# A decoder block on eight cores: every engine's queue and the weight transfers laid out anew, with VectorE and GpSimd taken as excluding each other

## The chip, the cores and the metric

The kernel runs on the 8 cores of one Trainium2 chip. Each core computes two of the sixteen sequences, no core talks to another, and the time is the device time of the slowest core, in microseconds (us). PE is TensorE, DVE is VectorE, ACT is ScalarE, POOL is GpSimd and SP is SyncE, which here issues every DMA.

## The reference

Per sequence (128 tokens, width 256) three residual blocks follow each other, each closed by a layer norm:

```python
# 1 mixture: running softmax-like sums, then a gated MLP (w_swiglu 2048x256, w_out 256x1024)
y = sigmoid(rms(q)) * cumsum(exp(rms(k)) * v) / (cumsum(exp(rms(k))) + 1e-6)
x = layernorm(x + x + (u * silu(g)) @ w_out.T)          # u, g = y @ w_swiglu.T
# 2 attention: 16 heads on the sequence itself and 16 on ctx, 8 key heads each, head width 128
xq = fp8(ln(x) / in_scale) * in_scale                   # for q, k, v, qx
q, k, qx, kx = ln per head of (xq @ w.T or ctx @ w.T);  v, vx without
cat = softmax(q k) v , softmax(qx kx) vx                # 4096 wide
x = layernorm(x + fp8(cat / smooth) @ wproj.T * scale)
# 3 experts: the 2 best of 8 by a router, a shared W1, W2 with a rank-16 change per expert
a_e = gelu_new(x @ W1 + b1 + 2 * B1_e(A1_e x));  out = sum_e w_e * (a_e @ W2 + 2 * B2_e(A2_e a_e))
x = layernorm(x + out)
```

## The kernel before, in words

Everything is unrolled and written out by hand: each engine's block is one list of calls of small helper functions (`project(pe, ("q", 5, 0))`, `split_low(dve, ("k", 0), 1)`), and the order of the list is the order of that engine's queue. Each helper waits on semaphores for what it needs. So an engine that waits holds up all that stands behind it in its list. The last number of an item is mostly the sequence t, 0 or 1.

**Mixture.** `qkv`, the running sums (`cumulate_weights`, `cumulate_values`), `quotient`, `turn_y`; then 16 steps g (8 per sequence): `gate_up(g)` on PE, `gate(g)` (silu) on ACT, `hidden(g)` on DVE, `mix_down(g)` on PE. `mixed_add(t)`, `mixed_statistics`, a root on POOL (`mixed_root_of`) and `mixed_apply(t)` close it.

**Weights.** One list `CHUNKS` of 39 pieces goes through a ring `raw` of 13 slots of 512 KB (line 302 issues a piece; a piece waits for the use of the one 13 places ahead of it). `vec`, 165 KB of small vectors, is a transfer of its own, and `vectors(dve)` works them up for `split_high`. The weights of q, k, v and of seven of the eight proj pieces are split in two parts of reduced precision: ACT makes the high part (`split_high`), and DVE or POOL the low part in two halves (`split_low`; on POOL a q, k or v half is two instructions, lines 1345 and 1346, a proj half is one). A ring of 8 holds the split pieces; half of its slots lie over memory that the mixture used.

**Attention.** 32 projections (`project`), 24 of them with a norm per head (`head_statistics` on DVE, `head_root` on POOL, `head_shifts` on DVE, `head_apply` mostly on ACT), transposes (`turn_heads`) and a copy out (`keep_heads`, `keep_v`). 16 units n (4 heads of a sequence each, in the order `ORDER`) go through `score` (PE), `row_max` (DVE), `exponent` (ACT), `reciprocal` (DVE), `normalise` (POOL), `turn_probs` (PE), `keep_probs` (ACT, DVE), `weigh` (PE), then on DVE `cat_scale`, `cat_steps` (three instructions, lines 1562, 1565, 1569), `cat_add` (DVE or POOL) and `cat_round`, and `project_out` (PE). `add_out(t)`, `ln_statistics`, `ln_root` (POOL) and `ln_apply(t)` close it.

**Experts.** `route`, `choose`, and 16 steps j of `plain`, `base`, `change`, `down`, `expert_out` on PE with `first`, `second` on ACT, `first_part`, `mix_parts` on DVE and `second_part` on POOL.

Which instruction reads what matters below. `row_max`, `cat_scale`, `head_statistics`, `keep_*` and `head_apply` on DVE read PSUM (tiles `cum`, `region`, `turn`, `p_last`); `cat_steps`, `cat_add`, `cat_round`, `split_low`, `head_shifts`, `ln_apply` read and write SBUF only, as everything on POOL does.

Of the kernel before, what the change touches and what calls it, by code (L numbers as in the profile page):

```python
# [78 lines left out]
ROOTED = [("kx", 0, 1), ("kx", 0, 0), ("q", 0, 0), ("k", 0, 0), ("k", 1, 0), ("q", 1, 0), ("q", 2, 0), ("q", 3, 0), ("kx", 1, 0), ("q", 0,
    1), ("k", 0, 1), ("q", 1, 1), ("q", 4, 0), ("k", 1, 1), ("q", 2, 1), ("q", 7, 0), ("q", 3, 1), ("q", 5, 0), ("q", 4, 1), ("q", 6, 0),  # L80
    ("q", 5, 1), ("q", 6, 1), ("kx", 1, 1), ("q", 7, 1)]
SHIFTED = {"dve": [("kx", 0, 1), ("kx", 0, 0), ("q", 0, 0), ("k", 0, 0), ("k", 1, 0), ("q", 1, 0), ("q", 2, 0), ("q", 3, 0), ("q", 0, 1),
    ("kx", 1, 0), ("q", 1, 1), ("q", 4, 0), ("k", 1, 1), ("q", 2, 1), ("q", 7, 0), ("q", 3, 1), ("q", 4, 1), ("q", 6, 0), ("q", 5, 1),
    ("q", 6, 1), ("kx", 1, 1), ("q", 7, 1)], "pool": []}
APPLIED = {"dve": [("k", 0, 1), ("q", 5, 0)], "act": [("kx", 0, 1), ("kx", 0, 0), ("q", 0, 0), ("k", 0, 0), ("q", 1, 0), ("k", 1, 0),
    ("q", 2, 0), ("q", 3, 0), ("q", 0, 1), ("kx", 1, 0), ("q", 4, 0), ("q", 1, 1), ("k", 1, 1), ("q", 2, 1), ("q", 7, 0), ("q", 3, 1),
    ("q", 4, 1), ("q", 6, 0), ("q", 5, 1), ("q", 6, 1), ("kx", 1, 1), ("q", 7, 1)]}
# [2091 lines left out]
```

## Time and profile before

| | us |
|---|---|
| median of 3 runs | 202.12 (202.06 to 203.31) |
| the profiled execution | 201.16 |
| its span on core 5, the slowest | 199.3 (all cores 196.1 to 199.3) |
| busy on core 5: PE, DVE, ACT, POOL | 178.0, 160.5, 131.5, 100.2 |
| bytes moved per core, DMA mean | 21.12 MB, 106 GB/s |

The span runs from the first to the last instruction of the core. Its stages on core 5: mixture of sequence 0 until 32.6, of sequence 1 until 52.2, attention until 150.3 (`ln_apply` of sequence 0), experts until 197.2, then the output transfer. Times in rows are from the span's start.

### The profile page before, as it was taken

How to read it: one execution, taken by the hardware profiler on the slowest of the kernel's cores; microseconds unless marked ns; L12 is line 12 of the kernel's file. 1: busy time of each engine (PE TensorE's matmuls, PEld its weight loads, DVE VectorE, ACT ScalarE, POOL GpSimd, SP SyncE). 2: the span in 40 equal slices, each digit the busy share in tenths (PEclk: the TensorE clock that was granted, in tenths of full speed). 3: DMA queues.
4: the chain of work that ended last, by engine and by line, in shares of the span. 5: the costliest groups of instructions: out<-in, count | busy, mean ns of one | idle time of the engine just before them, and what ended most of it. 6: DMA issues, size and time to landing. Idle time of an engine off the chain costs nothing.

```text
span 199.3 us, 3820 instructions; the slowest of 8 cores (196.1 to 199.3 us)
## 1 busy us (share of the span) xinstructions
PE 178.0 (89%) x1088; PEld 147.9 (74%) x1088; DVE 160.5 (81%) x437; ACT 131.5 (66%) x387; POOL 100.2 (50%) x135
## 2 busy tenths in 40 slices
PE   5999799898999799979999995999775999999990
PEld 5664799587857487858988694888664899999980
DVE  0056597988999999999999999999995896765373
ACT  4156497858999899799899776997440433434420
POOL 3130215824486695958964779486043504412231
PEclk9999999999999999999999999999996699999999
DMA  6999992199998202810000590000000000000001
GB/s 161 276 316 301 344 275 104 38 279 275 311 312 282 88 22 90 211 54 3 0 0 2 150 266 10 3 0 0 0 2 5 0 0 3 0 0 5 0 0 53
DMA packets 6355, 21.12 MB, mean 106 GB/s; under 512 B 704, under 2 KB 1088, under 8 KB 6336
## 3 DMA queue, kind: packets, MB, share of 16 engines
q1 hardware_dynamic: 6336, 20.89, 34.5%
q8 instruction: 9, 0.15, 0.3%
q14 instruction: 10, 0.08, 0.1%
HBM read 20.62 MB, written 0.26 MB: 105 GB/s over the span
## 4 chain that ended last, share of the span: by engine, by line
DVE 38%; PE 28%; issue 15%; DMA 10%; SPq 3%; POOL 2%; ACT 2%; POOLq 0%; DVEq 0%; ACTq 0%
DMA vec<-in_vec 7%; DVE head_stats L1611 5%; PE region L547 5%; DVE fstep L1565 4%; DVE negmax L1657 3%; PE region L669 3%; DMA raw<-in_v 3%; DVE catq L1692 3%; DVE fy L1562 3%; DVE fy L1672 2%; SPq L302 2%; DVE fsum L1687 2%; PE region L683 2%; PE region L559 2%; PE turn L355 2%
## 5 line engine op out<-in xcount | busy, mean ns | idle before, releaser
L1075 ACT ACTIVATE probs<-cum,negmax 128x128 f32<-128x128 f32 x64 | 23.1, 397 | 6.5 <-DVE negmax L1657 6.5
L1338 POOL TENSOR_TENSOR head_rstd<-head_rstd,half_neg 128x4 f32<-128x4 f32 x24 | 26.2, 1091 | 2.0
L1350 POOL TENSOR_TENSOR probs<-probs,precip 128x512 f32<-128x512 f32 x16 | 17.4, 1088 | 13.7 <-DVE precip L1662 13.7
L1057 ACT ACTIVATE qn<-region,head_shift,head_rstd 128x128 f32<-128x128 f32 x48 | 18.5, 505 | 4.2 <-DVE head_shift L1619 4.2
L1372 POOL TENSOR_TENSOR part<-act,weight 128x128 f32<-128x128 f32 x16 | 7.4, 468 | 25.0 <-ACT act L1120 15.5
L547 PEld LDWEIGHTS region<-yt,raw 128*128 128x128 f32 x128 | 15.9, 191 | 4.3 <-issue 3.9
L547 PE MATMUL region<-yt,raw 128*128 128x128 f32 x128 | 16.6, 277 | 2.8 <-DVE hid L1538 2.8
L1337 POOL TENSOR_SCALAR head_rstd<-head_stats 128x4 f32<-128x4 f32 x24 | 6.8, 283 | 22.7 <-DVE head_stats L1611 22.6
L355 PE MATMUL turn<-ident,qn 128*128 128x128 f32 x96 | 14.0, 274 | 1.4 <-ACT qn L1057 1.3
L1075 ACT ACTIVATION_READ_ACCUMULATOR probs<-cum,negmax 128x1 f32 x64 | 15.1, 236 | 0.0
L355 PEld LDWEIGHTS turn<-ident,qn 128*128 128x128 f32 x96 | 11.3, 140 | 4.2 <-ACT qn L1057 2.2
L1113 ACT ACTIVATE act<-region,vec 128x128 f32<-128x128 f32 x16 | 5.9, 369 | 9.8 <-PE region L676 4.8
L1692 DVE TENSOR_TENSOR catq<-fsum,fstep 128x512 fp32r<-128x512 bf16 (+1 forms) x16 | 11.8, 737 | 0.0
L1120 ACT ACTIVATE act<-region,vec 128x128 f32<-128x128 f32 x16 | 5.7, 368 | 9.3 <-PE region L683 9.2
L1082 ACT ACTIVATE pt<-turn 128x512 f32<-128x512 f32 x14 | 8.8, 627 | 4.4 <-PE turn L355 4.4
L327 ACT ACTIVATE split_early_high<-raw,fold 128x512 fp32r<-128x512 f32 x16 | 10.8, 734 | 1.3 <-DVE vec L1531 1.0
L607 PE MATMUL cum<-pt,v_cross 128*128 128x256 f32 x32 | 9.1, 409 | 2.9 <-DVE fy L1672 2.2
L1565 DVE TENSOR_SCALAR fstep<-fy 128x512 uint16<-128x512 uint16 x20 | 10.9, 544 | 0.7
L1345 POOL TENSOR_SCALAR raw<-raw,fold 128x512 f32<-128x512 f32 x5 | 8.3, 1668 | 5.7 <-ACT split_early_high L327 5.7
L1672 DVE TENSOR_TENSOR fy<-cum,smooth_recip 128x512 bf16<-128x512 f32 x16 | 10.9, 679 | 0.4 <-PE cum L607 0.3
L1346 POOL TENSOR_TENSOR split_early_low<-raw,split_early_high 128x512 fp32r<-128x512 f32 x8 | 10.8, 1357 | 0.2
L355 PE MATMUL turn<-ident,probs 128*128 128x128 f32 x64 | 10.2, 284 | 0.8 <-POOL probs L1350 0.8
(227 smaller groups left out, 571.8 us busy)
## 6 DMA issues: line engine op xcount, KB each, us to landing
raw<-in_q SPq DMA_DIRECT2D x8, 512.0 KB, 8.0
raw<-in_proj SPq DMA_DIRECT2D x8, 512.0 KB, 6.4
raw<-in_ug SPq DMA_DIRECT2D x4, 512.0 KB, 12.2
raw<-in_w SPq DMA_DIRECT2D x4, 512.0 KB, 6.7
raw<-in_vx SPq DMA_DIRECT2D x2, 512.0 KB, 7.6
raw<-in_kx SPq DMA_DIRECT2D x2, 512.0 KB, 9.0
raw<-in_out SPq DMA_DIRECT2D x2, 512.0 KB, 15.9
raw<-in_k SPq DMA_DIRECT2D x2, 512.0 KB, 16.0
```

The lines of the kernel that those rows point to most:

```text
L327: done = act.activation(split_at(0, s)[:, cols], raw[:, n % RAW_RING, cols], ACT.Identity, scale=scale)
L355: mm = pe.transpose(turn[:, n % 2, k * P:(k + 1) * P], block, ident[:])
L547: mm = pe.matmul(p_gu[g % 2][:, m * P:(m + 1) * P], whole_weights("ug", k // 2, slice(at, at + P)), yt[:, t, c, :], start=c == 0, stop=c = ...
L1057: done = act.activation(qn[:, NORM[item] % QN_RING, h, :], heads[:, h, :], ACT.Identity, bias=head_shift[:, n, h:h + 1], scale=head_rstd[: ...
L1075: done = act.activation(probs[:, n % 2, h, :], p_score[:, h, :], ACT.Exp, bias=negmax[:, n % 2, h:h + 1], accum_out=psums[:, n % 2, h:h + 1])
L1338: pool.tensor_tensor(rstd, rstd, half_neg[:, 0:UNIT], ALU.pow).then_inc(rooted, 1)
L1346: pool.tensor_tensor(low, rows, high, ALU.subtract).then_inc(low_done["pool"], 1)
L1350: pool.tensor_tensor(probs[:, n % 2], probs[:, n % 2], precip[:, n % 2, :].unsqueeze(2).to_broadcast([P, UNIT, P]), ALU.mult).then_inc(p_n ...
L1565: dve.tensor_scalar(s.bitcast(U16), y.bitcast(U16), BF16_EXPONENT, None, ALU.bitwise_and).then_inc(done, 1)
L1611: done = dve.bn_stats(head_stats[:, n % NORM_RING, h:h + 2, :].rearrange("p h s -> p (h s)"), heads[:, h:h + 2, :].rearrange("p h d -> p d ...
L1672: dve.tensor_tensor(cy[:, n % 2].rearrange("p (h t) -> p h t", h=UNIT), p_pv, smooth_recip[:, at:at + UNIT].unsqueeze(2).to_broadcast([P, ...
L1692: dve.tensor_tensor(catq[:, n % CAT_RING].rearrange("p h t -> p (h t)"), unit_sum(n), cstep[:, n % 2], ALU.subtract).then_inc(cat_ready, 1)
```

## The change

The list of every engine is written in a new order, and some steps change their engine. Unit order (`ORDER`) stays. Counted by calls: DVE takes over 9 halves of `split_low` from POOL (of k, q, v, proj) and gives 5 to it; DVE also takes over `cat_add` of units 1, 9 and 14, so that POOL keeps 10 halves instead of 13 and one `cat_add` instead of four. Between DVE and ACT, `head_apply ("kx", 0, 1)`, four copies out and `keep_xt` 1 go to DVE, and seven copies out (two `keep_v`, four `keep_heads`, `keep_probs` 7) go to ACT. The ring of split pieces starts at its second slot, and the banks of PSUM for the projections are dealt out again. One `stay_busy` (four transposes that only keep PE occupied) between the first two `qkv` steps moves behind `cumulate_values` 0.

```diff
-CAT_SUMS = {"dve": [0, 2, 3, 4, 5, 6, 7, 8, 10, 11, 12, 15], "pool": [1, 9, 13, 14]}
+CAT_SUMS = {"dve": [0, 1, 2, 3, 4, 5, 6, 7, 8, 9, 10, 11, 12, 14, 15], "pool": [13]}
+FIRST_SLOT = 1
-LAST_OF = [max(n for n, (_, s) in enumerate(ORDER) if s == t) for t in range(SEQS)]
+LAST_OF = [UNIT_OF[PHASES - 1, t] for t in range(SEQS)]
...
-            s = number % SPLIT_RING
+            s = (number + FIRST_SLOT) % SPLIT_RING
...
-                for n in range(2, 8):
-                    load_weights(sp, n)
+                load_weights(sp, 2)
+                load_weights(sp, 3)
                 sp.dma_start(vec[:], a["vec"]).then_inc(vec_loaded, 16)
-                for n in range(8, len(CHUNKS)):
+                for n in range(4, len(CHUNKS)):
                     load_weights(sp, n)
...
                 qkv(pe, 0, 0)
-                stay_busy(pe, 4, ("ctx",))
                 qkv(pe, 1, 0)
...
                 keep_context(dve)
+                vectors(dve)
+                weigh_values(dve, 0)
                 negate(dve, 0)
...
+                load_table(act, ACT.Gelu_apprx_tanh)
                 keep_xt(act, 0)
                 keep_probs(act, 15)
-                load_table(act, ACT.Gelu_apprx_tanh)
                 keep_low(act, 0)
```

SP's queue, the first transfers, before and then now. Each `raw` row is a piece of weights.

```order
L302 DMA raw<-in_q 128x1024
L302 DMA raw<-in_vx 128x1024
L302 DMA raw<-in_ug 128x1024
L302 DMA raw<-in_kx 128x1024
L302 DMA raw<-in_ug 128x1024 x2
L492 DMA vec<-in_vec 128x330
L302 DMA raw<-in_out 128x1024
L302 DMA raw<-in_k 128x1024
```

```order
L303 DMA raw<-in_q 128x1024
L303 DMA raw<-in_vx 128x1024
L493 DMA vec<-in_vec 128x330
L303 DMA raw<-in_k 128x1024
L303 DMA raw<-in_kx 128x1024
L303 DMA raw<-in_ug 128x1024
L303 DMA raw<-in_k 128x1024
L303 DMA raw<-in_out 128x1024
L303 DMA raw<-in_ug 128x1024 x2
```

`vec` stands four pieces earlier, and the ug pieces stand behind k; the fourth ug piece is the thirteenth piece in both. Later in the list, the piece that waits for the slot of vx 0 is v 0 with v 1 behind it before, and q 3 with v 0 behind it now.

POOL's queue from `normalise` 10 to `normalise` 15 (`probs` rows), before and then now; `fsum` is a `cat_add`, `split_..._low` a proj half.

```order
L1350 TENSOR_TENSOR probs<-probs,precip 128x512 x2
L1337 TENSOR_SCALAR head_rstd<-head_stats 128x4
L1338 TENSOR_TENSOR head_rstd<-head_rstd,half_neg 128x4
L1356 TENSOR_TENSOR fsum<-fy,fstep 128x512
L1350 TENSOR_TENSOR probs<-probs,precip 128x512
L1346 TENSOR_TENSOR split_early_low<-raw,split_early_high 128x512
L1350 TENSOR_TENSOR probs<-probs,precip 128x512
L1346 TENSOR_TENSOR split_early_low<-raw,split_early_high 128x512
L1350 TENSOR_TENSOR probs<-probs,precip 128x512
L1356 TENSOR_TENSOR fsum<-fy,fstep 128x512
```

```order
L1352 TENSOR_TENSOR probs<-probs,precip 128x512
L1339 TENSOR_SCALAR head_rstd<-head_stats 128x4
L1340 TENSOR_TENSOR head_rstd<-head_rstd,half_neg 128x4
L1352 TENSOR_TENSOR probs<-probs,precip 128x512 x4
L1358 TENSOR_TENSOR fsum<-fy,fstep 128x512
L1363 TENSOR_TENSOR ln_rstd<-ln_den,half_neg 128x1
L1352 TENSOR_TENSOR probs<-probs,precip 128x512
```

Two proj halves and one `cat_add` have left this stretch.

DVE's queue at `reciprocal` 13 (`precip`), which releases `normalise` 13 on POOL, before and then now.

```order
L1662 RECIPROCAL precip<-psums 128x4
L1562 TENSOR_SCALAR fy<-fy 128x512
L1565 TENSOR_SCALAR fstep<-fy 128x512
L1569 TENSOR_SCALAR fstep<-fstep 128x512
L1687 TENSOR_TENSOR fsum<-fy,fstep 128x512
L1672 TENSOR_TENSOR fy<-cum,smooth_recip 128x512
```

```order
L1658 RECIPROCAL precip<-psums 128x4
L1653 TENSOR_REDUCE negmax<-cum 128x4
L1668 TENSOR_TENSOR fy<-cum,smooth_recip 128x512
L1595 TENSOR_TENSOR split_early_low<-raw,split_early_high 128x512
L1558 TENSOR_SCALAR fy<-fy 128x512
L1561 TENSOR_SCALAR fstep<-fy 128x512
```

Behind the reciprocal there stood three instructions on SBUF, and now there stand two that read PSUM (`cum`).

## Rows read from the trace of the kernel before

**Rows 1.** Page, part 4: shares of the chain that ended last

```profile
DVE 38%; PE 28%; issue 15%; DMA 10%; SPq 3%; POOL 2%; ACT 2%; POOLq 0%; DVEq 0%; ACTq 0%
```

**Rows 2.** Stages: stretch, length, busy us of PE, PEld, DVE, ACT, POOL, clock, DMA

```profile
20.00:32.60 12.60, 11.60 (x87) 10.74 (x86) 9.27 (x27) 9.74 (x25) 4.14 (x4) 1.00 0.85 284
32.60:52.20 19.60, 17.83 (x112) 15.30 (x111) 17.58 (x47) 14.86 (x38) 9.98 (x13) 1.00 0.65 186
52.20:80.00 27.80, 26.07 (x136) 18.61 (x134) 27.44 (x67) 26.02 (x75) 20.10 (x24) 1.00 0.55 173
80.00:106.80 26.80, 25.09 (x158) 21.49 (x159) 26.46 (x66) 24.08 (x80) 20.64 (x23) 1.00 0.18 50
106.80:150.30 43.50, 37.46 (x248) 31.82 (x246) 42.21 (x92) 31.97 (x107) 26.17 (x26) 1.00 0.18 50
150.30:197.20 46.90, 41.94 (x292) 38.27 (x292) 31.38 (x127) 15.90 (x45) 14.47 (x23) 0.93 0.00 1
```

**Rows 3.** DVE in order of time at 137: start, us, instruction

```profile
137.47 1.06 DVE L1565 TENSOR_SCALAR fstep<-fy 128x512 uint16<-128x512 uint16 x1
138.56 1.26 DVE L1569 TENSOR_SCALAR fstep<-fstep 128x512 bf16<-128x512 bf16 x1
```

**Rows 4.** POOL in order of time at the same place

```profile
137.33 1.04 POOL L1350 TENSOR_TENSOR probs<-probs,precip 128x512 f32<-128x512 f32 x1 [1.92 <-DVE precip L1662]
138.33 1.33 POOL L1346 TENSOR_TENSOR split_early_low<-raw,split_early_high 128x512 fp32r<-128x512 f32 x1
```

**Rows 5.** `cat_scale`, all 16: shortest, median, longest ns

```profile
L1672 DVE TENSOR_TENSOR fy<-cum,smooth_recip x16: 659/680/692, 76.7 to 158.7; 128x512 bf16<-128x512 f32 x16
```

**Rows 6.** The middle line of `cat_steps`, all 20, the same way

```profile
L1565 DVE TENSOR_SCALAR fstep<-fy x20: 293/294/1325, 38.1 to 160.4; 128x512 uint16<-128x512 uint16 x20
```

**Rows 7.** `cat_add` on DVE, all 12, the same way

```profile
L1687 DVE TENSOR_TENSOR fsum<-fy,fstep x12: 397/416/1475, 83.5 to 161.2; 128x512 bf16<-128x512 bf16 x12
```

**Rows 8.** DVE by line and form, 106.8 to 151.4: busy us, mean ns

```profile
L1565 DVE TENSOR_SCALAR fstep<-fy 128x512 uint16<-128x512 uint16 x9 | 5.1, 570 | 0.3
L1687 DVE TENSOR_TENSOR fsum<-fy,fstep 128x512 bf16<-128x512 bf16 x8 | 4.4, 549 | 0.0
L1562 DVE TENSOR_SCALAR fy<-fy 128x512 bf16<-128x512 bf16 x9 | 4.2, 463 | 0.0
L1569 DVE TENSOR_SCALAR fstep<-fstep 128x512 bf16<-128x512 bf16 x9 | 3.6, 402 | 0.3
```

**Rows 9.** POOL by line and form, the same stretch

```profile
L1350 POOL TENSOR_TENSOR probs<-probs,precip 128x512 f32<-128x512 f32 x9 | 9.9, 1096 | 13.1 <-DVE precip L1662 13.1
L1346 POOL TENSOR_TENSOR split_early_low<-raw,split_early_high 128x512 fp32r<-128x512 f32 x5 | 6.9, 1388 | 0.0
...
L1356 POOL TENSOR_TENSOR fsum<-fy,fstep 128x512 f32<-128x512 bf16 x2 | 2.9, 1432 | 0.6 <-DVE fstep L1569 0.6
```

**Rows 10.** Transfer of `vec`, issued at 6.70: KB, us to landing

```profile
vec<-in_vec SPq DMA_DIRECT2D x1, 165.0 KB, 13.7
```

**Rows 11.** Transfer of the fourth ug piece, issued at 9.79

```profile
raw<-in_ug SPq DMA_DIRECT2D x1, 512.0 KB, 18.5
```

**Rows 12.** PE at `gate_up` 5 and 6

```profile
27.52 1.98 PE L547 MATMUL region<-yt,raw 128*128 128x128 f32 x16
```

**Rows 13.** DVE at `quotient` 0

```profile
17.00 0.42 DVE L1517 TENSOR_TENSOR y<-cum,den 128x256 f32<-128x256 f32 x1
```

**Rows 14.** ACT at the v pieces, issued at 37.63 and 38.96

```profile
42.13 1.34 ACT L327 ACTIVATE split_late_high<-raw,fold 128x512 fp32r<-128x512 f32 x2 [1.17 <-DMA raw<-in_v]
...
45.70 1.34 ACT L327 ACTIVATE split_late_high<-raw,fold 128x512 fp32r<-128x512 f32 x2 [2.06 <-DMA raw<-in_v]
```

**Rows 15.** DVE by line, whole span: a q half, a copy out

```profile
L1601 DVE SCALAR_TENSOR_TENSOR split_late_low<-raw,fold,split_late_high 128x512 fp32r<-128x512 f32 x6 | 4.3, 745 | 0.0
L1642 DVE TENSOR_SCALAR qt<-turn,vec 128x512 f32<-128x512 f32 x5 | 4.0, 799 | 0.0
```

**Rows 16.** POOL, 52.2 to 106.8: the first instruction of a q half

```profile
L1345 POOL TENSOR_SCALAR raw<-raw,fold 128x512 f32<-128x512 f32 x3 | 4.9, 1622 | 0.0
```

More of the change, by code:

```diff
@@ L1197, in _ @@
                 keep_heads(act, ("q", 4, 0))
+                head_apply(act, ("k", 1, 1))
+                keep_v(act, ("v", 1, 0))
                 exponent(act, 4)
-                split_high(act, ("proj", 1))
+                split_high(act, ("proj", 2))
                 keep_probs(act, 3)
+                keep_heads(act, ("k", 1, 1))
                 head_apply(act, ("q", 7, 0))
                 exponent(act, 5)
+                keep_probs(act, 4)
                 head_apply(act, ("q", 3, 1))
-                keep_probs(act, 4)
@@ L1222, in _ @@
-                keep_heads(act, ("q", 6, 0))
-                keep_probs(act, 8)
-                split_high(act, ("proj", 5))
-                exponent(act, 10)
-                keep_heads(act, ("q", 7, 0))
+                keep_heads(act, ("q", 7, 0))
+                head_apply(act, ("q", 5, 1))
+                keep_probs(act, 8)
+                keep_heads(act, ("q", 6, 0))
+                exponent(act, 10)
+                split_high(act, ("proj", 6))
                 keep_probs(act, 9)
-                head_apply(act, ("q", 5, 1))
+                keep_heads(act, ("q", 5, 1))
@@ L1914, in _ @@
-                head_shifts(dve, ("kx", 1, 0))
+                head_shifts(dve, ("q", 0, 1))
+                head_apply(dve, ("k", 0, 1))
+                keep_probs(dve, 0)
+                keep_resid(dve, 0)
+                keep_v(dve, ("vx", 1, 1))
+                head_statistics(dve, ("q", 4, 0))
+                keep_heads(dve, ("q", 0, 1))
+                keep_heads(dve, ("k", 0, 1))
                 reciprocal(dve, 1)
-                round_sum(dve, 1, 1)
-                head_apply(dve, ("k", 0, 1))
@@ L1941, in _ @@
-                head_shifts(dve, ("q", 2, 1))
-                cat_scale(dve, 1)
-                keep_heads(dve, ("q", 1, 1))
-                cat_round(dve, 0)
-                row_max(dve, 4)
-                head_statistics(dve, ("q", 7, 0))
-                keep_heads(dve, ("k", 1, 1))
-                cat_scale(dve, 2)
-                cat_steps(dve, 1)
-                head_shifts(dve, ("q", 7, 0))
+                row_max(dve, 4)
+                head_statistics(dve, ("q", 4, 1))
+                cat_add(dve, 1)
@@ L1951, in _ @@
+                head_shifts(dve, ("q", 7, 0))
+                cat_round(dve, 0)
+                cat_scale(dve, 2)
+                keep_heads(dve, ("q", 1, 1))
+                reciprocal(dve, 4)
+                head_statistics(dve, ("q", 5, 0))
                 head_statistics(dve, ("q", 3, 1))
[L1952 removed]
                 cat_steps(dve, 2)
[L1954 removed]
                 row_max(dve, 5)
[L1956 removed]
+                split_low(dve, ("proj", 1), 1)
@@ L1966, in _ @@
+                head_statistics(dve, ("q", 5, 1))
+                row_max(dve, 6)
+                cat_add(dve, 2)
+                cat_steps(dve, 3)
+                head_shifts(dve, ("q", 4, 1))
+                cat_round(dve, 2)
+                cat_add(dve, 3)
                 head_apply(dve, ("q", 5, 0))
-                cat_round(dve, 2)
-                head_shifts(dve, ("q", 4, 1))
-                cat_steps(dve, 3)
                 cat_scale(dve, 4)
                 row_max(dve, 7)
+                split_low(dve, ("proj", 3), 0)
@@ L1972, in _ @@
                 reciprocal(dve, 6)
-                cat_add(dve, 3)
-                head_statistics(dve, ("q", 5, 1))
                 head_statistics(dve, ("q", 6, 0))
+                cat_scale(dve, 5)
                 cat_steps(dve, 4)
-                split_low(dve, ("proj", 2), 1)
+                cat_round(dve, 3)
+                cat_add(dve, 4)
+                cat_steps(dve, 5)
+                row_max(dve, 8)
                 reciprocal(dve, 7)
-                cat_scale(dve, 5)
-                row_max(dve, 8)
@@ L1981, in _ @@
-                cat_add(dve, 4)
-                cat_round(dve, 3)
-                split_low(dve, ("proj", 3), 0)
+                cat_round(dve, 4)
+                head_statistics(dve, ("q", 6, 1))
+                cat_add(dve, 5)
                 head_shifts(dve, ("q", 6, 0))
-                cat_steps(dve, 5)
-                cat_round(dve, 4)
-                split_low(dve, ("proj", 3), 1)
+                split_low(dve, ("proj", 4), 0)
+                split_low(dve, ("proj", 5), 1)
+                reciprocal(dve, 8)
@@ L2007, in _ @@
                 row_max(dve, 11)
-                keep_resid(dve, 1)
+                cat_add(dve, 7)
                 head_shifts(dve, ("q", 6, 1))
-                cat_add(dve, 7)
                 cat_steps(dve, 8)
+                cat_round(dve, 7)
+                cat_add(dve, 8)
+                split_low(dve, ("proj", 7), 0)
+                reciprocal(dve, 11)
                 cat_scale(dve, 9)
-                cat_round(dve, 7)
-                reciprocal(dve, 11)
+                row_max(dve, 12)
```

637 lines of the change are left out of this document (311 added, 326 removed), and 12 rows, old and new, of tables (PROJECTED, TURNS).

## The prediction, made before the change ran

> **What bounds the kernel now.** I read the shares of the chain that ended last first: DVE 38%, PE 28%, DMA 10% [rows 1]. Such shares mix stages, so the table by stage comes next [rows 2]. The reader is to compare, in each stretch, the busy time of an engine with the stretch's length. From 52.2 to 150.3 DVE is busy 27.44 + 26.46 + 42.21 = 96.1 of 98.1 us: attention is DVE's. PE is at 86% in its last part (37.46 of 43.50), and ACT at 94% in its first (26.02 of 27.80). From 150.3 on PE is the engine (41.94 of 46.90), and before 52.2 no engine is full: DVE idles 3.3 + 2.0 us there.
>
> Then: is DVE's 96 us all work? The instructions in order of time say no. At 137.33 POOL begins `normalise` 13, and ends at 138.37. DVE's step of 137.47 takes 1.06 us and ends at 138.53; the next takes 1.26 and ends at 139.82, when POOL's proj half of 138.33 is done (139.66) [rows 3, 4]. The same line takes 293 ns at its shortest and 1325 at its longest [rows 6]. So a DVE instruction between SBUF tiles stands until the wide POOL instruction in flight is through. An instruction of DVE that reads PSUM does not: all 16 `cat_scale` lie between 659 and 692 ns [rows 5].
>
> The Trainium skill states this in "SBUF — State Buffer", section "SBUF: two separate sides": the two engines share one pair of ports as an exclusive lock for a whole instruction, but on DVE's side only for fast-mode or two-SBUF-input instructions. That speaks against taking the two engines as excluding each other always: if all pairs did, each us of POOL work removed would give a us. The measured share below is 0.3, and the sum takes that one.
>
> **What stalls cost, and what of it goes.** From 106.8 to 151.4, mean less floor [rows 6 to 8]: line 1565 9 x (570 - 293) = 2.5; 1562 and 1569, of the same width, 9 x (463 - 293) = 1.5 and 9 x (402 - 293) = 1.0; 1687 8 x (549 - 416) = 1.1. Together 6.1 us, a lower bound since smaller groups are left out. The wide POOL work beside it is 9.9 + 6.9 + 2.9 [rows 9] and one more half at 1.4: 21.1 us. That is 0.3 us of stall per us of wide POOL work.
>
> *Late part (units 8 to 15).* POOL loses six halves less two, that is four at 1.39, and one of two `cat_add` at 1.43: 5.6 + 1.4 = 7.0 us. At 0.3 that is **-2.1**. Besides, the first DVE instructions behind each `reciprocal` n matter, since it releases `normalise` n. Before, in ten of sixteen cases a DVE instruction was held by a `normalise` (I counted them down the two orders of time; that of unit 13 stands in rows 3). In the new list the next two read PSUM after eight reciprocals (13 is one), and eight are left with an SBUF instruction there. Two fewer at 1.06 - 0.29 = 0.77 is **-1.5**. Bounds: 0, since in the run the pairs slip against each other, and -3 if it holds for all.
>
> *Early part (mixture's end to unit 8).* POOL had three q or v halves, two proj halves and a `cat_add`; it gets four and three, and no `cat_add`. A q half on POOL is 1.62 + 1.39 = 3.0 [rows 9, 16]. So +3.0 + 1.4 - 1.4 = +3.0 us, at 0.3 **+0.9**.
>
> **DVE's own work.** A recorded time overlaps the next by some 0.08 us (137.47 + 1.06 = 138.53 against 138.56 is without it, where it stalls), so I price an instruction at its mean less 0.08: q half 0.66, copy out 0.72 [rows 15], `keep_v`, `cat_scale`, `cat_round`, proj half about 0.60 as [rows 5], `cat_add` 0.34 [rows 7]. Early, DVE loses three q/v halves, three `keep_heads`, two `keep_v`: 1.98 + 2.16 + 1.20 = 5.3. It gains one half, three `keep_heads`, `keep_probs` 0, `keep_resid` 0 (0.33), `cat_add` 1, and four steps that stood behind `row_max` 8 before (`cat_round` 3, `cat_add` 4, `cat_steps` 5, half proj 3, together 2.4): 0.66 + 2.16 + 0.60 + 0.33 + 0.34 + 2.4 = 6.5. Net **+1.2**. Late, those 2.4 are gone, and so are half (proj 3, 1), `keep_probs` 7 and `cat_round` 13 (1.8, the last moved behind `ln_apply` 0, where PE has four steps to do before it needs it); four proj halves and `cat_add` 9 come (2.4 + 0.34). Net **-1.4**. Bounds of both: 0.5 either way for the price of an overlap.
>
> **The mixture.** Ahead of 52.2 DVE takes on `head_apply` (four pieces, 1.3) and a net of two halves (1.3), and gives away a copy (0.7) and `keep_resid` (0.3). All of it lies in the 5.3 us of idle time; without that cover it would cost 1.6. `vec` landed at 6.70 + 13.7 = 20.4 [rows 10]; it now stands four pieces earlier, at about 1.6 us a piece, so at about 14. That looks like a gain, as ACT's first `split_high` waited for it. But the fourth ug piece, the thirteenth in both orders, landed at 9.79 + 18.5 = 28.3 [rows 11], and `gate_up` 6, its first user, ran from about 28.4 (second half of the 1.98 us from 27.52) [rows 12]. PE was thus already at the transfers' pace, and behind `gate_up` 6 it has the same matmuls to do. **0**, with -0.3 and +1 as bounds. One `stay_busy` less (0.44) goes the same way.
>
> In the second half ACT waits 1.17 and 2.06 us for the two v pieces, which land at 42.1 and 45.7 [rows 14], since v 0 waits for the slot of vx 0 and v 1 for a later one. Now q 3 and v 0 are issued together when that slot is free, so the second should land at 43.7 to 45.7. Half of the difference to 45.7 is 1.0; `head_apply` of k stands ahead of `gate` 15 now and takes some back. **-0.6**, bounds -2 and 0.
>
> **The experts.** The same matmuls in almost the same order, PE-bound. The table load (1.3 us) moves ahead of `keep_xt` 0, into a wait of ACT; `turn_probs` 15 goes ahead of `route` 0 into PE's wait for that copy. **-0.3**, bounds -1 and +0.5. The clock fell there in the trace before (mean 0.93, against 1.00 [rows 2]) behind a stretch in which PE was little busy; that stretch is kept.
>
> **What gives it back.** The late part would go from 43.5 to 43.5 - 2.1 - 1.5 - 1.4 = 38.5 us. PE is busy 37.46 of it [rows 2], so it would be at 97%, and in its order it still waits for units. I give back **+1.4** (bounds 0 and +3: all but 2 us of the gain).
>
> **Sum.** Mixture 0 - 0.6, early +0.9 + 1.2, late -2.1 - 1.5 - 1.4 + 1.4, experts -0.3: **-2.4 us**. The profiled execution took 201.16 and would take 198.8. The median of the runs is 202.12, 1 us above it; from there **199.7**.
>
> **Rivals.**
> *It cancels: 201.7.* ACT takes the place of DVE early. It has 1.8 us of idle time in 52.2 to 80 [rows 2], and by its list about 1 us more work up to the exponent of unit 3 and 3 us more up to unit 8. Then the early part costs 2 us more than reckoned less what slack is left, and the late part gives its 3.6. For it: both neighbours are near full. Against: ACT had 2.7 us idle in 80 to 106.8. Chance 0.27.
> *Better placed than counted: 197.3.* The new pairs hold in the run, the count of held instructions falls to near the eight or below, each at 0.77, and PE follows: the 1.4 is not given back and placement is -2.5. Against: PE at 97%. Chance 0.12.
> *Slower, 203.8: unit 1 comes too late.* `score` 1 now stands behind the projections k 0, v 0, q 0, vx 1 of sequence 1, and `row_max` 1 on DVE behind 14.2 us of work from `mixed_add` 1 on (8.8 before). ACT reaches `exponent` 1 after 18.9 us of its own work from its table load (13.8 before), some 2 us later than DVE should get there. From the point where DVE or PE is later than that, each us holds `exponent` 1, and behind it on ACT v, q 6, q 7 and `head_apply` of q 4, and so unit 2 and 3. Four us late there is, less the 2 us of slack and with the late gain halved, +1.7. Chance 0.14.
> *Slower by `vec`: 203.5.* DVE's `vectors` is now third in its list, ahead of `weigh_values` 0 and `negate` 0, on which `quotient` 0 rests (17.0 before [rows 13]). At a landing of 14.2, `quotient` comes at 19.1 and `gate_up` 5 ends just before 28.3; each us later is a us. If it takes 13.7 us from its new issue at 4, it lands at 17.7: +3.5, less half of the gain. Chance 0.04.
> The forecast itself has 0.43.
>
> **The numbers.** About 1% is what a measurement of this kernel can tell from no change: 200.1 and 204.1 around 202.1. Faster than 200.1: all of the better case (0.12) and 0.31 of the forecast's 0.43, whose own range is 198.4 to 201, together 0.43. Slower than 204.1: half of the two slower cases (0.09 of 0.18), which are priced just under it, and a tail of 0.05 of the cancelling case, 0.14. The rest, 0.43, lies within 1%. The range runs from 197.2 (mixture at its bound of -2 and placement at -3 with part of it given back) to 203.8, the price of the first slower case; some 0.05 is left below it and 0.15 above.
>
> **What the profile of the changed kernel would show.** `vec` lands near 14 and the fourth ug piece still near 28.3; `mixed_add` 1 about half a us earlier; wide POOL work 7 us less after unit 8; the mean of line 1565's instruction there down from 570 towards 450 ns; DVE's idle time in attention up from 2 to about 3.5 us, PE's busy share late above 90%. The prediction is wrong if `gate_up` 6 is no longer at the transfers' pace, if stalls do not fall with POOL's work, or if DVE idles by more than 4 us before unit 3.

## The result and the profile after

The changed kernel took **191.4 us** (median of four runs, 190.3 to 192.3) against 202.6 (202.1 to 203.3) for the kernel before: ratio 0.944, 95% interval 0.938 to 0.950. The forecast was 199.7, the range 197.2 to 203.8; the gain is more than four times the 2.4 us forecast. The profiled execution took 192.25 us with a span of 190.5 on core 7. Executions in which one die was disturbed are left out of all times here, and cores 0 and 1 of the profile of a_ring for the same reason.

Stages of core 7, in the columns of [rows 2]. The first stretch ends with the mixture of sequence 0, then follow the end of the mixture of sequence 1, unit 3, `row_max` 8, and `ln_statistics` 0, where [rows 2] has `ln_apply` 0, 2 us later.

```profile
20.00:35.00 15.00, 15.00 (x94) 13.14 (x93) 10.96 (x26) 7.43 (x20) 2.42 (x4) 0.87 0.63 220
35.00:54.50 19.50, 18.23 (x115) 15.13 (x114) 16.55 (x44) 17.12 (x43) 7.83 (x10) 1.00 0.72 207
54.50:80.80 26.30, 24.83 (x130) 18.22 (x129) 25.83 (x67) 25.44 (x75) 21.91 (x25) 1.00 0.43 152
80.80:108.50 27.70, 27.04 (x167) 23.13 (x168) 26.37 (x68) 26.71 (x84) 23.30 (x26) 1.00 0.00 1
108.50:141.30 32.80, 32.43 (x233) 29.52 (x231) 31.95 (x85) 28.35 (x102) 17.27 (x17) 1.00 0.37 122
141.30:188.00 46.70, 41.84 (x296) 38.15 (x296) 32.94 (x134) 15.97 (x45) 14.68 (x24) 0.96 0.01 4
```

The reader is to look at the fifth row: the stretch that took 41.5 us before (106.8 to 148.3) takes 32.8, and PE and DVE are both busy in 97% to 99% of it. The 0.87 of the first row is particular to this core and core 6: there the granted clock was 0.81 from 15.2 to 30.4 us, where cores 2 to 5 had 1.00. The chain that ended last [rows 1] now reads:

```profile
PE 49%; ACT 11%; DVE 10%; POOL 9%; DMA 9%; issue 8%; SPq 1%; POOLq 0%; ACTq 0%; DVEq 0%
```

DVE's share of the path has fallen from 38% to 10%. Since the cores differ by some us in the mixture, I compare the stages as a mean over the eight cores, each from the starts of `ln_stats` and of `row_max` (`negmax`) in the order of time:

| stage, mean of 8 cores, us | before | after | difference | forecast |
|---|---|---|---|---|
| to `mixed_add` 0 | 32.6 | 33.5 | +0.9 | 0 |
| mixture of sequence 1 | 19.1 | 18.5 | -0.6 | -0.6 |
| early, to `row_max` 8 | 54.1 | 54.0 | -0.1 | +2.1 |
| late, to `ln_statistics` 0 | 41.5 | 32.8 | -8.7 | -3.6 |
| experts | 47.5 | 46.4 | -1.1 | -0.3 |

So the late part made the result. The five differences add up to -9.6 for a mean core; the two profiled executions, each on its slowest core, differ by 8.9 (201.16 and 192.25), and the medians by 11.2. What makes the medians differ by more was not traced.

The middle line of `cat_steps` [rows 6] and `cat_add` [rows 7] over the whole span:

```profile
L1561 DVE TENSOR_SCALAR fstep<-fy x20: 293/294/297, 39.8 to 152.3; 128x512 uint16<-128x512 uint16 x20
L1683 DVE TENSOR_TENSOR fsum<-fy,fstep x15: 408/418/584, 85.4 to 153.1; 128x512 bf16<-128x512 bf16 x15
```

The longest of 20 is 297 ns where it was 1325. The late part by line and form. The line numbers have moved by four: the three `cat_steps` are lines 1558, 1561 and 1565 now, with means of 284, 294 and 417 ns where [rows 8] had 463, 570 and 402, and `cat_add` is line 1683, with 438 for 549.

```profile
L1565 DVE TENSOR_SCALAR fstep<-fstep 128x512 bf16<-128x512 bf16 x9 | 3.8, 417 | 0.3
L1683 DVE TENSOR_TENSOR fsum<-fy,fstep 128x512 bf16<-128x512 bf16 x8 | 3.4, 438 | 0.0
L1561 DVE TENSOR_SCALAR fstep<-fy 128x512 uint16<-128x512 uint16 x8 | 2.4, 294 | 0.3
L1558 DVE TENSOR_SCALAR fy<-fy 128x512 bf16<-128x512 bf16 x8 | 2.3, 284 | 0.0
```

The 417 is no sign of holding in this stretch. One of the nine is an instruction of 1.40 us that began before it:

```profile
107.21 1.40 DVE L1565 TENSOR_SCALAR fstep<-fstep 128x512 bf16<-128x512 bf16 x1
```

The other eight take 0.29 us each. And POOL's wide instructions there, against [rows 9]:

```profile
L1352 POOL TENSOR_TENSOR probs<-probs,precip 128x512 f32<-128x512 f32 x9 | 10.8, 1199 | 14.0 <-DVE precip L1658 14.0
L1348 POOL TENSOR_TENSOR split_early_low<-raw,split_early_high 128x512 fp32r<-128x512 f32 x1 | 1.5, 1491 | 0.0
L1348 POOL TENSOR_TENSOR split_late_low<-raw,split_late_high 128x512 fp32r<-128x512 f32 x1 | 1.3, 1274 | 0.0
L1358 POOL TENSOR_TENSOR fsum<-fy,fstep 128x512 f32<-128x512 bf16 x1 | 1.2, 1152 | 1.4 <-DVE fstep L1565 1.4
```

POOL's wide work fell by 6.2 us to 14.8 (7.0 were reckoned), but nine `normalise` are still there, and they have become longer: 1199 ns against 1096. DVE and POOL at unit 9 show why.

```profile
115.37 0.17 DVE L1658 RECIPROCAL precip<-psums 128x4 f32<-128x4 f32 x1
115.46 0.66 DVE L1688 TENSOR_TENSOR catq<-fsum,fstep 128x512 fp32r<-128x512 bf16 x1
116.04 0.76 DVE L1607 BATCH_NORM_STATS2 head_stats<-region 128x6 f32<-128x256 f32 x2
116.71 0.67 DVE L1668 TENSOR_TENSOR fy<-cum,smooth_recip 128x512 bf16<-128x512 f32 x1
117.30 0.68 DVE L1653 TENSOR_REDUCE negmax<-cum 128x4 f32<-128x512 f32 x1
```

```profile
115.62 1.40 POOL L1352 TENSOR_TENSOR probs<-probs,precip 128x512 f32<-128x512 f32 x1 [2.01 <-DVE precip L1658]
116.98 1.27 POOL L1348 TENSOR_TENSOR split_late_low<-raw,split_late_high 128x512 fp32r<-128x512 f32 x1
```

Right behind the reciprocal stands `cat_round`, which is on SBUF. It starts 0.16 us before POOL gets going, is through in its 0.66 us, and now it is POOL that waits: 1.40 instead of 1.04. The next three rows of DVE read PSUM, last until 117.98, and take their usual time. What decides is therefore the second instruction behind the reciprocal, and those that follow while POOL is still at it. Counted over the whole trace, ten of the sixteen `normalise` held a DVE instruction before, and two do now (unit 7 by 0.17 us, unit 15 by 0.71 us behind the late stretch).

For the experiments I split each stretch of DVE on the slowest core into three: **wait** (gaps over 0.15 us), **held** (what an instruction took beyond its usual time, where that is over 0.1 us; the usual time is the lower quartile of its form over these traces), and **work**, the rest.

| kernel | early: length, wait, held, work | late: length, wait, held, work |
|---|---|---|
| before | 54.1, 0.0, 5.5, 48.7 | 41.5, 0.0, 8.6, 33.0 |
| after | 54.0, 1.1, 3.0, 49.9 | 32.8, 0.2, 0.3, 32.3 |

### The profile page after: what moved, and what is told of

Its sections match the earlier page's. It is cut to its first block, busy times and chain, and to the rows that moved or that the text cites. A ratio compares the mean times of both kernels' runs of the same rounds, so it can differ in the third digit from the quotient of the medians.

```text
span 190.5 us, 3820 instructions; the slowest of 8 cores (184.2 to 190.5 us)
## 1 busy us (share of the span) xinstructions
PE 176.5 (93%) x1088; PEld 148.4 (78%) x1088; DVE 151.4 (79%) x444; ACT 130.5 (68%) x385; POOL 92.1 (48%) x129
## 4 chain that ended last, share of the span: by engine, by line
PE 49%; ACT 11%; DVE 10%; POOL 9%; DMA 9%; issue 8%; SPq 1%; POOLq 0%; ACTq 0%; DVEq 0%
PE p_last L626 8%; PE region L548 6%; DMA vec<-in_vec 5%; PE turn L356 5%; PE cum L608 5%; ACT qn L1058 5%; PE cum L592 4%; DMA raw<-in_v 4%; POOL head_rstd L1340 3%; PE region L670 3%; PE region L576 2%; ACT probs L1076 2%; PE cum L576 2%; ACT split_early_high L328 2%; PE region L560 2%
## 5 line engine op out<-in xcount | busy, mean ns | idle before, releaser
L1340 POOL TENSOR_TENSOR head_rstd<-head_rstd,half_neg 128x4 f32<-128x4 f32 x24 | 25.4, 1058 | 2.0
L1352 POOL TENSOR_TENSOR probs<-probs,precip 128x512 f32<-128x512 f32 x16 | 18.9, 1179 | 15.4 <-DVE precip L1658 15.4
L548 PEld LDWEIGHTS region<-yt,raw 128*128 128x128 f32 x128 | 16.9, 204 | 2.2 <-issue 1.8
L1076 ACT ACTIVATION_READ_ACCUMULATOR probs<-cum,negmax 128x1 f32 x64 | 16.9, 279 | 0.0
L1653 DVE TENSOR_REDUCE negmax<-cum 128x4 f32<-128x512 f32 x16 | 10.8, 676 | 0.1
L1607 DVE BATCH_NORM_STATS2 head_stats<-region 128x6 f32<-128x256 f32 x28 | 10.4, 416 | 0.0
L328 ACT ACTIVATE split_early_high<-raw,fold 128x512 fp32r<-128x512 f32 x14 | 9.8, 781 | 0.7 <-DMA raw<-in_v 0.7
L1067 ACT ACTIVATE qt<-turn,vec 128x512 f32<-128x512 f32 x12 | 10.0, 843 | 0.3 <-PE turn L356 0.3
L560 PE MATMUL region<-raw,hid 128*128 128x256 f32 x32 | 9.1, 393 | 0.8 <-DVE hid L1534 0.8
L1794 DVE TENSOR_TENSOR mixed<-act,weight 128x128 f32<-128x128 f32 x16 | 5.1, 316 | 6.1 <-PE p_last L709 3.0
```

The costliest lines, as they stand in the source:

```text
L328: done = act.activation(split_at(0, s)[:, cols], raw[:, n % RAW_RING, cols], ACT.Identity, scale=scale)
L548: mm = pe.matmul(p_gu[g % 2][:, m * P:(m + 1) * P], whole_weights("ug", k // 2, slice(at, at + P)), yt[:, t, c, :], start=c == 0, stop=c = ...
L560: pe.matmul(p_mix[:, t, :], hid[:, g % 3, :], whole_weights("out", k // 4, slice((k % 4) * D, (k % 4 + 1) * D)), start=g == 0, stop=k == F ...
L1076: done = act.activation(probs[:, n % 2, h, :], p_score[:, h, :], ACT.Exp, bias=negmax[:, n % 2, h:h + 1], accum_out=psums[:, n % 2, h:h + 1])
L1340: pool.tensor_tensor(rstd, rstd, half_neg[:, 0:UNIT], ALU.pow).then_inc(rooted, 1)
L1352: pool.tensor_tensor(probs[:, n % 2], probs[:, n % 2], precip[:, n % 2, :].unsqueeze(2).to_broadcast([P, UNIT, P]), ALU.mult).then_inc(p_n ...
```

## The experiments

**a_order: placement alone, undone.** The same work on every engine; for example at unit 11:

```diff
+                reciprocal(dve, 11)
                 cat_add(dve, 8)
                 split_low(dve, ("proj", 7), 0)
-                reciprocal(dve, 11)
                 cat_scale(dve, 9)
```

> The changed kernel, with the same work on each engine, but behind seven of the reciprocals of units 8 to 14 two or more instructions on SBUF stand on VectorE before the ones that read PSUM (the reciprocal moves ahead of them, or one of them is moved up behind it). Theory Place (a VectorE instruction between SBUF tiles pays when it starts while a wide GpSimd instruction is in flight, so what counts is what stands second behind a reciprocal): seven instructions held for 0.7 to 0.9 us each, 5 us more between the eighth row_max and the layer norm, 196.4 in all. Theory Amount (0.3 us of stall for each us of wide GpSimd work, as the prediction had it): no change, 191.4, within 1.

Measured 198.6 us (ratio 0.981, 0.977 to 0.985), 7.2 over the changed kernel. The late stretch went to 38.3 us on each core, +5.5; on the slowest: held 6.1, work 32.2. The two profiled executions differ by 5.4 us (197.66 and 192.25); the rest of the 7.2 is not placed. DVE and POOL at unit 12:

```profile
131.07 0.18 DVE L1654 RECIPROCAL precip<-psums 128x4 f32<-128x4 f32 x1
131.16 0.41 DVE L1679 TENSOR_TENSOR fsum<-fy,fstep 128x512 bf16<-128x512 bf16 x1
131.49 1.53 DVE L1591 TENSOR_TENSOR split_early_low<-raw,split_early_high 128x512 fp32r<-128x512 f32 x1
```

```profile
131.33 1.14 POOL L1348 TENSOR_TENSOR probs<-probs,precip 128x512 f32<-128x512 f32 x1 [3.57 <-DVE precip L1654]
```

The second instruction, a half of 0.68 us, takes 1.53: 0.85 of hold. No work has changed its engine, so Amount is refuted, and Place has the size of the late stretch right (5 forecast, 5.5 measured), though not the total (196.4).

**a_amount: four halves and `cat_add` 9, given back to POOL.** The order of the rest stays. Two of the halves:

```diff
 normalise(pool, 8)
+split_low(pool, ("proj", 4), 0)
 normalise(pool, 9)
+split_low(pool, ("proj", 5), 1)
```

> The changed kernel, with four proj halves and cat_add 9 given back to GpSimd, the halves right behind normalise 8, 9, 11 and 12, the VectorE order else unchanged. Amount: 7 us more wide GpSimd work at 0.3 is +2.1, VectorE loses 2.7 us of work: 190.8. Place: each half makes the stretch behind a normalise 2.3 us long where the two PSUM readers cover 1.3, so one or two SBUF instructions are held, about 1 us for each of the five, +5 less 2.7: 193.7.

194.0 us (0.957, 0.953 to 0.960). Late stretch 35.7, +2.9: wait 0.4, held 5.8, work 29.4. Place again (+2.3 forecast). Each half lengthens the time for which POOL holds DVE behind its `normalise`. POOL at unit 8, and what DVE then does:

```profile
112.08 1.04 POOL L1348 TENSOR_TENSOR probs<-probs,precip 128x512 f32<-128x512 f32 x1
113.08 1.32 POOL L1344 TENSOR_TENSOR split_early_low<-raw,split_early_high 128x512 fp32r<-128x512 f32 x1
```

```profile
112.70 0.57 DVE L1559 TENSOR_SCALAR fy<-fy 128x512 bf16<-128x512 bf16 x1
113.30 1.24 DVE L1562 TENSOR_SCALAR fstep<-fy 128x512 uint16<-128x512 uint16 x1
```

**b_light and b_order: each part alone, put into the kernel before.**

```diff
 # b_light: from POOL to DVE
-cat_add(pool, 9)
+cat_add(dve, 9)
 # b_order, at unit 9
 reciprocal(dve, 9)
 split_low(dve, ("proj", 4), 1)
-cat_round(dve, 5)
 cat_scale(dve, 7)
 head_statistics(dve, ("q", 6, 1))
 row_max(dve, 10)
+cat_round(dve, 5)
```

> The kernel before, with four proj halves (5 both, 6, 7) and cat_add 9 moved from GpSimd to VectorE, the order else as it was. Amount: -2.1 of stall and +2.7 of VectorE work, 203.2. Place: these halves stood right behind a normalise and each held an SBUF instruction for about 1 us, so -5 and +2.7: 200.3.

> The kernel before, with the same work on each engine; behind the reciprocals 8, 9, 10, 11, 13 and 14 the VectorE list now has the instructions that read PSUM (cat_scale, row_max, head_statistics), and what stood there on SBUF follows them. Place: the six normalises hold nothing any more, 0.77 us each, -4.6, of which some may be lost to PE: 198 to 200. Amount: no change, 202.6, within 1.

b_light: 201.0 us (0.991, 0.988 to 0.994). Late 40.1: held 4.4 instead of 8.6, work 35.8 instead of 33.0. This speaks for Place (200.3) against Amount (203.2), though the gain is smaller than Place expected. b_order: 205.1 us (1.011, 1.007 to 1.015), slower, where Place had said 198 to 200. On the slowest core held fell only from 8.6 to 6.1, and a wait of 4.9 us appeared in a late stretch of 44.6 us:

```profile
134.25 0.69 DVE L1653 TENSOR_REDUCE negmax<-cum 128x4 f32<-128x512 f32 x1 [2.54 <-PE cum L587]
...
145.62 0.69 DVE L1653 TENSOR_REDUCE negmax<-cum 128x4 f32<-128x512 f32 x1 [2.18 <-PE cum L587]
```

Two `row_max` had been drawn ahead of the moment at which PE has the score. An instruction that reads PSUM avoids the hold only if its data is there.

But 2.0 us of the first wait came with a lower clock. On the slowest core PE was busy 2.26 of 4.00 us (123.7 to 127.7), and then the granted clock was 0.50 (the lower level, 1.2 GHz) from 128.8 to 135.6; the same happened on cores 1, 3, 4 and 5. On cores 0, 2 and 6 it stayed at 1.00 in this part. There the wait was 0.51 us and the late stretch 42.6 us:

```profile
130.16 0.69 DVE L1653 TENSOR_REDUCE negmax<-cum 128x4 f32<-128x512 f32 x1 [0.51 <-PE cum L587]
```

Why it fell on five cores and not on the other three stays open: PE was busy 2.42 of 4.0 us at the same place on core 0. With the clock at 1.00 the new order thus gave +1.1 us late (42.6 against 41.5), where -4.6 had been reckoned.

**b_both: the two together, without those two moves.**

```diff
 # against b_order
-cat_scale(dve, 9)
-row_max(dve, 12)
-head_statistics(dve, ("q", 7, 1))
+cat_scale(dve, 9)
+head_shifts(dve, ("kx", 1, 1))
+cat_add(dve, 8)
+row_max(dve, 12)
```

> The kernel before with the four halves and cat_add 9 on VectorE as in b_light, and the order behind the reciprocals as in b_order, but row_max 12 and row_max 14 left where they were (they waited 4.7 us for score in b_order). Place: late stalls fall from 9.3 us to about 3, VectorE's work rises by 2.7: 3.5 us off, 199.2. Amount: as b_light, 201.0 (measured) and no more.

198.4 us (0.983, 0.980 to 0.987): late 39.2, wait 0.0, held 2.9, work 36.3. Place had named 199.2 and 3 us. In the kernel before, holding could thus be taken from 8.6 to 2.9 us, but the five moved pieces cost DVE 3.3 us there.

**a_undo: both late parts undone in the changed kernel.** The halves and `cat_add` 9 are on POOL as in a_amount, the order behind the reciprocals is as in a_order.

> The changed kernel with both late parts undone: four halves and cat_add 9 on GpSimd as in a_amount, and instructions on SBUF behind the reciprocals of units 9 to 14 as in a_order. Theory Place: from the eighth row_max to the layer norm the stretch took 41.5 us before, 32.8 changed, 38.3 with the order undone (+5.5) and 35.7 with the halves returned (+2.9). If holding is the whole cause, both together give back all of it: 41 us, 199.5 in all. If the rest of the new order (what stands where on ScalarE and TensorE) carries part of the gain, the two leave it below 38.5 us, since a half behind a normalise then holds what the order would have held anyway.

198.6 us (0.981, 0.974 to 0.987). The late stretch is 38.7 us on six cores and 39.9 on two, cores 4 and 7, where the granted clock fell to 0.50 for 3.4 us in this stretch, behind a wait of PE of 1.8 us (core 5 had the same wait, and its clock stayed at 1.00). 38.7 is neither 41 nor below 38.5, but close to the second. So +5.9 comes back of 8.7, and the parts (+5.5, +2.9) do not add: a half right behind a `normalise` holds what the order would have held anyway. On those six cores: wait 0.7, held 8.3, work 29.8; on the slowest, core 7: wait 2.9, held 7.3, work 29.7. Held is thus back at what it was before (8.6), and what does not come back is work, 3.2 us less than before. That is what the change took out of this stretch: the four steps ahead of `row_max` 8, and the half, the copy and the `cat_round`, reckoned at 2.4 + 1.8 = 4.2. In the change itself they pay for the halves that DVE took over.

**probe: which pairs of instructions exclude each other.** A block ahead of the kernel, with POOL in a row of one kind and DVE in pairs beside it:

```diff
+ to = slots[:, 12 + i]
+ pool.tensor_tensor(to, wide_in[:, 0:512], wide_in[:, 512:1024], ALU.subtract)      # phase 1
+ pool.tensor_scalar(to, wide_in[:, 0:512], wide_in[:, 0:1], None, ALU.mult)         # phase 2
+ pool.tensor_tensor(to[:, 0:4], wide_in[:, 0:4], wide_in[:, 512:516], ALU.pow)      # phase 3
```

> The changed kernel with a block ahead of it, so its total time tells nothing. In the block GpSimd runs 14 instructions in a row of one kind (phase 1: the two-input f32 128x512 of a half or a normalise; phase 2: the one-input tensor_scalar 128x512; phase 3: the 128x4 power of a root; phase 4: nothing), and beside them VectorE runs pairs: bf16 tensor_scalar on SBUF, copy from PSUM, bf16 two-input on SBUF, two-input with one operand in PSUM, f32 two-input on SBUF, copy from PSUM, f32 tensor_scalar on SBUF. Theory Place: in phase 1 the four SBUF kinds take up to 1 us longer than in phase 4 and the three PSUM kinds do not; phase 3 holds nothing. Theory Exclusive (any two instructions exclude each other): the PSUM kinds are held in phase 1 too.

DVE in phase 1, x2 being a pair:

```profile
4.87 2.68 DVE L523 TENSOR_SCALAR raw<-xn 128x512 bf16<-128x512 bf16 x2
7.48 1.28 DVE L525 COPY raw<-p_last 128x512 f32<-128x512 f32 x2
8.68 2.92 DVE L527 TENSOR_TENSOR raw<-xn 128x512 bf16<-128x512 bf16 x2
11.52 1.28 DVE L529 TENSOR_TENSOR raw<-p_last,kt_self 128x512 f32<-128x512 f32 x2
12.72 3.44 DVE L531 TENSOR_TENSOR raw<-kt_self 128x512 f32<-128x512 f32 x2
```

and in phase 2, beside the one-input instruction:

```profile
23.93 0.49 DVE L523 TENSOR_SCALAR raw<-xn 128x512 bf16<-128x512 bf16 x2 [3.74 <-POOLq L507]
24.34 1.28 DVE L525 COPY raw<-p_last 128x512 f32<-128x512 f32 x2
25.54 0.75 DVE L527 TENSOR_TENSOR raw<-xn 128x512 bf16<-128x512 bf16 x2
26.21 1.28 DVE L529 TENSOR_TENSOR raw<-p_last,kt_self 128x512 f32<-128x512 f32 x2
27.41 1.28 DVE L531 TENSOR_TENSOR raw<-kt_self 128x512 f32<-128x512 f32 x2
```

In phase 1 everything between SBUF tiles waits, about 1 us each (2.68 against 0.49 for two); what has an operand in PSUM never does, also with its second operand in SBUF. Phases 3 and 4 read like phase 2, except for one kind that is slower in phase 2, the f32 `tensor_scalar` (1.37 us for two against 0.99). So Place holds with one addition: POOL's one-input instruction (line 1345, the first of a q, k or v half, 1.6 us) holds little. In the two kernels it holds somewhat more than in the probe: beside it a DVE instruction lost 0.43 us at most (`cat_round` at 88.32 in the changed kernel, 1.11 us for 0.68), where the second instruction of a half cost up to 1.1. Why the kernels differ from the probe in this is open.

**a_vec: `vectors` later.**

```diff
-vectors(dve)
 weigh_values(dve, 0)
...
 invert(dve, 0)
+vectors(dve)
```

> The changed kernel with vectors behind invert 0 on VectorE and exp_q 1 ahead of the first split_high on ScalarE. If the wait for vec (2.4 us on VectorE) is what moved quotient 0 from 16.7 to 17.9 in the mean over the cores, quotient 0 comes back by 1.2 us; the end of mixture 0 follows it only as far as the transfers let it: 0 to -1 in all, 190.9. If the transfers set the pace of that part, nothing moves but quotient 0.

191.2 us (0.945, 0.940 to 0.950), no change, and quotient 0 stayed at 17.8 us in the mean (17.9 in the changed kernel, 16.7 before). Neither branch of what I expected describes this: the wait for `vec` was gone and its place was taken by one on PE, since `weigh_values` 0 stands ahead of `negate` 0 in the new order.

**a_ring: other slots for three pieces.**

```diff
+slots = [n % RAW_RING for n in range(len(CHUNKS))]
+slots[16:19] = slots[29:32] = [4, 5, 3]
```

> The changed kernel with q 3, v 0 and proj 0 in other slots of the raw ring: q 3 takes the slot of k 0 and v 0 that of kx 0, free long before, and only proj 0 waits for that of vx 0. On five of the eight cores ScalarE waited 1 to 2 us for q 3 and v 0, and the mixture ended at 53 to 54.5 us there against 49.6 to 50 on the other three. If these waits are the cause, all cores come to 50 and the slowest core gains 2 to 3 us: 189. If the spread has another cause, 191.4.

187.8 to 189.1 us (0.933, 0.929 to 0.938), the first branch. ACT on core 3, the changed kernel and then this one:

```profile
42.79 1.34 ACT L328 ACTIVATE split_late_high<-raw,fold 128x512 fp32r<-128x512 f32 x2 [1.28 <-DMA raw<-in_q]
45.21 1.34 ACT L328 ACTIVATE split_early_high<-raw,fold 128x512 fp32r<-128x512 f32 x2 [1.08 <-DMA raw<-in_v]
```

```profile
41.52 1.34 ACT L334 ACTIVATE split_late_high<-raw,fold 128x512 fp32r<-128x512 f32 x2
42.74 1.33 ACT L334 ACTIVATE split_early_high<-raw,fold 128x512 fp32r<-128x512 f32 x2
```

The mixture of sequence 1 takes 17.1 us on the six cores of its profile, where it took 18.5 in the mean and up to 20.2.

**best1: the best of these.** The slots of a_ring; on DVE `negate` 0, `weigh_values` 0, `vectors` behind `invert` 0, and

```diff
 row_max(dve, 7)
-split_low(dve, ("proj", 3), 0)
 reciprocal(dve, 6)
 head_statistics(dve, ("q", 6, 0))
+split_low(dve, ("proj", 3), 0)
```

> The raw slots of a_ring, with negate 0 and weigh_values 0 in the place they had before the change, vectors behind invert 0, exp_q 1 ahead of the first split_high, and the proj 3 half that a pair of GpSimd halves held for 0.85 us two steps later behind head_statistics of q 6. a_ring gives 188.3. If negate behind weigh_values is what made quotient 0 later, it comes back from 17.9 to 16.7 us; the held half gives 0.85 at the most: 187.5. If the mixture keeps to the pace of the transfers, only the half shows, 187.9.

188.3 us (187.4 to 189.1; ratio 0.928, 0.922 to 0.933). That is a_ring's median, and against its ratio (0.933) the intervals overlap, so the total shows no gain over a_ring; the stages do show where it went. The moved half did more than its 0.85 us in its place: the early stretch fell from 54.0 to 52.4, as `cat_steps` 5, which had been held for 1.11 us, came free too; 0.7 of it was lost again late (33.5). Quotient 0 stayed at 18.0.

## Why the prediction was wrong

*What bounds the kernel.* Right: DVE in attention (96.1 of 98.1 us busy), and a hold by POOL's wide two-input instructions from which PSUM readers are exempt; the probe shows the hold.

*The price of a stall, the step that failed.* I took 0.3 us of stall for each us of wide POOL work and let it follow the amount: -2.1 late, +0.9 early. a_order shows that the amount is not what counts: the same POOL work gives 0.3 or 6.1 us of hold. 0.3 was a mean over pairs that cost between nothing and about 1 us each. It was also too low as a mean: the 6.1 us of stall left out a `split_low` (1.76 us), a `cat_round` (1.53) and a `keep_resid` (0.83), and the stretch had 8.6.

*Placement, priced and mis-sized.* -1.5 for "two fewer" of ten, which leaves eight; two are left in the run. I counted an instruction on SBUF right behind the reciprocal as held. It is not: it starts before POOL does, and POOL waits. What counts is the second one, and how far a half behind the `normalise` stretches the lock. The two late terms, -3.6 together, measured -8.3 (held 8.6 to 0.3). This is the largest part of the miss. That the tail, the rival "better placed than counted", was put at 197.3 came of the same rule.

*Early.* Forecast +0.9 of stall, measured -2.5 (5.5 to 3.0). Of the 3.0 us for a q half, 1.6 are its first instruction, which holds 0.43 us at most. The rest I take to be placement again, which is argued: no run takes these 2.5 us apart. best1 points that way, since moving one half there took another 1.8 us of hold away (3.0 to 1.1). DVE's own work, +1.2, measured +1.2. DVE's idle time rose from 0.0 to 1.1.

*DVE's own work late.* Forecast -1.4, measured -0.7.

*What gives it back.* Forecast +1.4 because PE was busy 37.46 us and would be at 97% of 38.5. These us were no floor. Up to `ln_statistics` 0 PE was busy 36.33 us before (244 matmuls) and 32.43 now (233): eleven fewer matmuls fall into it, and the others took less time as recorded. PE is at 99% now, and DVE waits 0.2 us.

*The mixture.* `vec` landed at 3.57 + 10.2 = 13.8, as said. The end of sequence 0 came 0.9 us later, within the bounds of 0 but not its value; quotient 0 is 1.2 us later, and neither a_vec nor best1 brought it back, so its cause stays open (the order of the transfers and the missing `stay_busy` weren't tried). The step behind the 0, that PE stays at the transfers' pace, does not hold on the slowest core. The fourth ug piece, issued at 9.89, is there at 27.4, and `gate_up` 6, its first user, begins at 30.14, with PE busy all of the 15.0 us to 35.0:

```profile
raw<-in_ug SPq DMA_DIRECT2D x1, 512.0 KB, 17.5
```

```profile
30.14 1.09 PE L548 MATMUL region<-yt,raw 128*128 128x128 f32 x8
```

Part of that is the clock of this core (0.81 from 15.2 to 30.4). It does not explain the mean: in a_order, with the same mixture and a granted clock of 1.00 there on all cores, sequence 0 ends at 33.4 us in the mean, against 32.6 before. Sequence 1: -0.6 forecast and measured in the mean; but the slowest core, which sets the time, ended its mixture at 54.5, where 52.7 was the latest before. Of the spread from 49.5 to 54.5, a_ring removes the part that sequence 1 makes (17.1 to 20.2 us); its six cores end the mixture at 49.3 to 51.0. That of sequence 0 (32.4 to 35.0) remains open, but for the clock on cores 6 and 7.

*The experts.* -0.3 forecast, -1.1 measured. The granted clock was 0.96 on core 7 where it was 0.93 on core 5 [rows 2]; of the rest, from `ln_statistics` 1 to the last `ln_apply` took 31.8 us on each core instead of 32.4.

*The rivals.* "Unit 1 comes too late" had the time of `row_max` 1 right (68.9 against 62.4) and its effect wrong: counted from `ln_stats` 1, `row_max` 3 came 1.4 us earlier. ACT as the new bound early: 26.71 of 27.70 us busy before `row_max` 8, close, and at a small loss: PE waited 0.81 us for ACT at 81.0, and DVE then 0.92 us for PE, most of its 1.1. That the two engines exclude each other always I had set aside for the share of 0.3, and for PSUM readers and POOL's 128x4 instructions that was right.

The Trainium skill, "SBUF — State Buffer", section "SBUF: two separate sides", says that whoever starts first has the shared pair for its whole instruction, and which DVE instructions need the pair. Phase 1 of the probe and the `normalise` of 1.40 us agree with that (2.68 against 0.49 us for two, PSUM unchanged). Phases 2 and 3 differ from it: beside POOL's one-input instruction only the f32 `tensor_scalar` grew, by 0.2 us each, and beside its 4-wide one nothing did, and the measurement decides. Read as a rule on single pairs in the order, and not against a mean share, it would have pointed to a larger gain late.

## What to carry to other kernels

A hold between two engines is priced pair by pair, in the order in which the instructions meet, and not by the busy time of either: look up what stands second and third behind the instruction that releases the other engine. Put there what reads PSUM and has its data already, and keep a second wide instruction from following the first. Moving work between the engines without looking at the place (b_light) or the place without the due time (b_order) gave 0.9% and -1.1% here (a part of the -1.1% is the clock), where the whole change gave 5.6%.

When a ring of slots is filled in order, one slot that comes free late holds back all transfers behind it; three slot numbers exchanged gave 1.1% (a_ring against the changed kernel).

## What the runs showed of the hardware that I had not expected

- The hold works both ways: a `normalise` that starts during a DVE instruction on SBUF takes 1.40 us instead of 1.04.
- In the probe POOL's one-input f32 `tensor_scalar` of 128x512 (1.6 us) and its power of 128x4 (1.0 us) leave DVE's bf16 and two-input instructions at their usual time (0.49 and 0.75 us for two); only DVE's f32 `tensor_scalar` grows beside the first (1.37 against 0.99 for two). In the kernels the first held some DVE instructions for up to 0.43 us.
- A hold does not depend on the size of the DVE instruction: before, `head_shifts` of 128x4, 0.15 us otherwise, took 1.18 us at 83.90, beside a half that POOL had begun at 83.77.
- A two-input DVE instruction with one operand in PSUM is exempt as a copy from PSUM is (1.28 us for two in every phase).
- Eight cores with the same program spread from 49.5 to 54.5 us at the mixture's end: on the later cores ACT waited for q 3 and v 0 (1.28 and 1.08 us on core 3).
- With the same program the granted clock fell to 0.50 for 6.8 us in the late stretch of b_order on five cores and on three not; the stretch took 44.6 to 44.8 us on the five and 42.6 to 42.7 on the three.
